# Merged transfers of the attention's key and value parts, side jobs at other groups, and Pool in the place of DVE for some of them

**Profile.** The page is one execution under the profiler, slowest core; times in us unless marked ns, Lnnn a source line. Parts: engine busy times, 40 slices in busy tenths (PEclk is TensorE's granted clock), DMA queues, the critical chain, the costliest instruction groups (busy, mean ns, idle before and its releaser), DMA issues.

```text
span 462.3 us, 7936 instructions
## 1 busy us (share of the span) xinstructions
PE 411.7 (89%) x2208; PEld 291.2 (63%) x2208; DVE 355.4 (77%) x923; ACT 318.5 (69%) x930; POOL 253.8 (55%) x277
## 2 busy tenths in 40 slices
PE   8978879899699889988679896897999999999995
PEld 6666757687587667655345444554567777788783
DVE  5768786877998869888948795598856798879763
ACT  4466559788678667776759696798984575686452
POOL 3303257888776777722534364444437874666663
PEclk9999998999999999999979897999999999999998
DMA  6830024374033144350332442621315343433640
GB/s 182 265 115 2 0 94 136 137 283 156 22 112 95 31 151 127 113 153 25 91 89 63 127 134 73 140 70 47 81 46 170 119 137 97 131 118 98 190 124 23
DMA packets 48170, 50.47 MB, mean 109 GB/s; under 512 B 6644, under 2 KB 34876, under 8 KB 48128
## 3 DMA queue, kind: packets, MB, share of 16 engines
q1 hardware_dynamic: 48128, 49.98, 36.0%
HBM read 43.00 MB, written 6.96 MB: 108 GB/s over the span
## 4 chain that ended last, share of the span: by engine, by line
PE 17%; POOL 11%; issue 7%; DVE 7%; ACT 7%; SPq 4%; DMA 3%; POOLq 0%; DVEq 0%
POOL hidl L512 10%; ACT EX L1240 5%; PE P L1590 4%; PE P L1607 4%; SPq L362 3%; DVE nm L955 3%; PE P L1597 3%; PE P L1316 2%; PE P L1318 1%; PE P L1317 1%; DMA attention_rows<-O 1%; PE P L1458 1%; DMA KS<-kv_parts 1%; DVE tmp L1024 1%; DMA kv_parts<-kvs 1%
## 5 line engine op out<-in xcount | busy, mean ns | idle before, releaser
L512 POOL TENSOR_TENSOR hidl<-tmp,hidh 128x512 fp32r<-128x512 f32 x116 | 149.3, 1298 | 66.0 <-ACT hidh L1181 60.7
L1240 ACT ACTIVATE EX<-P 128x256 f32<-128x256 f32 x256 | 95.5, 400 | 29.6 <-PE P L1597 29.3
L1181 ACT ACTIVATE hidh<-tmp 128x512 fp32r<-128x512 f32 (+1 forms) x116 | 73.3, 632 | 59.8 <-DVE tmp L920 29.1
L955 DVE TENSOR_REDUCE nm<-P 128x2 fp32r<-128x512 f32 x128 | 82.8, 680 | 29.3 <-PE P L1590 28.2
L1316 PE MATMUL P<-XH,WH 128*128 128x512 f32 x172 | 74.7, 434 | 4.9 <-DVE tmp L920 3.1
L556 POOL TENSOR_TENSOR qs<-qT,rz 128x128 f32<-128x128 f32 x64 | 25.7, 423 | 82.1 <-DVE rz L963 82.1
L1590 PE MATMUL P<-VS,KS 128*128 128x512 f32 x128 | 60.2, 470 | 10.1 <-DMA KS<-kv_parts 8.4
L1318 PE MATMUL P<-XL,WH 128*128 128x512 f32 x172 | 68.3, 397 | 0.0
L1317 PE MATMUL P<-XH,WL 128*128 128x512 f32 x172 | 67.9, 395 | 0.0
L920 DVE TENSOR_TENSOR tmp<-P,G 128x512 f32<-128x512 f32 x64 | 43.3, 685 | 19.6 <-issue 9.7
L1240 ACT ACTIVATION_READ_ACCUMULATOR EX<-P 128x1 f32 x256 | 57.4, 224 | 0.0
(11 more groups left out here) (144 smaller groups left out, 721.2 us busy)
## 6 DMA issues: line engine op xcount, KB each, us to landing
G<-gate_rows SPq DMA_DIRECT2D x56, 256.0 KB, 3.6
VS<-zero_rows SPq DMA_DIRECT2D x8, 512.0 KB, 5.3
kv_parts<-kvs SPq DMA_DIRECT2D x16, 256.0 KB, 2.9
VS<-kv_parts SPq DMA_DIRECT2D x96, 32.0 KB
KS<-kv_parts SPq DMA_DIRECT2D x96, 32.0 KB
G<-gate_rows SPq DMA_DIRECT2D x8, 224.0 KB, 3.0
G<-gate_rows SPq DMA_DIRECT2D x8, 192.0 KB, 3.3
G<-gate_rows SPq DMA_DIRECT2D x8, 160.0 KB, 3.4
```

Source lines behind the costliest of these rows:

```text
L512: nc.gpsimd.tensor_tensor(hidl[:, u % 4, :], source, hidh[:, u % 4, :].bitcast(fp32), ALU.subtract).then_inc(s["low_ready"], 1)
L955: v.tensor_reduce(nm1[:, k // UPG % 4, k % UPG, :], P[:, bank_s1(k), :].rearrange("p (j s) -> p j s", j=2), AX.X, ALU.max, negate=True).th ...
L1181: sc.activation(hidh[k, u % 4, :], source[k], ACT.Copy).then_inc(s["high_ready"], 1)
L1240: last = sc.activation(ex1(g, j)[:, h * S:(h + 1) * S], P[:, bank_s1(k), n * S:(n + 1) * S], ACT.Exp, accum_out=Z1[:, g % 4, j, h:h + 1])
```

**Old kernel.**

| | before |
|---|---|
| median time | 467.43 us |
| profiled execution, its time | 464.08 us |
| profiled execution, its span | 462.3 us |
| PE, DVE, ACT, POOL busy | 411.7, 355.4, 318.5, 253.8 us |
| stores of `kvs`: transfers, KB each | 16, 256.0 |
| loads of `VS` and of `KS`: transfers, KB each | 96 and 96, 32.0 |
| `VS<-zero_rows`: transfers, KB each, us to landing | 8, 512.0, 5.3 |
| write of the zeros issued, gate rows' write issued | 19.66 us, 27.33 us into the span |
| PE idle until `KS<-kv_parts` landed, longest two | 4.5 us, the two together 8.4 us |

**Reference program.**

```python
h = _layernorm(x) * (1 + ca) + sa
x = x + ga * _L1_attn_ref(h, ...)
def _L1_attn_ref(x, Wq, bq, Wk, bk, Wv, bv, temperature):      # b = 8, t = 256, d = 128, h = 16, dh = 8
    q = (x @ Wq + bq).reshape(b, h, dh, t)
    k = (x @ Wk + bk).reshape(b, h, dh, t)
    v = (x @ Wv + bv).reshape(b, h, dh, t)
    attn = softmax(jnp.einsum('bhdt,bhds->bhts', k, v) * temperature, axis=-1)
    return jnp.einsum('bhdt,bhts->bhds', q, attn).reshape(b, t, d)
```

**Change tried.** A tile's `kvs` is written by six transfers of 64 KB in place of one of 256 KB, with the doubled parts already doubled in the scratch tensor, whose fourth slot holds zeros that are written early in the kernel by four transfers of 512 KB. A batch is then loaded by five transfers (one for `KS`, four for `VS`) in place of 24. The two clearings of `KS` are gone; the gate rows wait for all writes of zeros. For tiles 8 to 15 Pool forms `kvs`, and Pool applies the layer norms of the last part before the attention and of the first two parts behind it. The bank of the projections comes free with `kvf` rather than `kvs`. Side jobs stand at other groups or units.

```diff
             sp.dma_start(scratch["zero"], WT[...]).then_inc(s["zeros_out"], 16)
+            for k in range(2):
+                for half in range(2):
+                    rows = scratch["kv"][k, half * TOK // 4:(half + 1) * TOK // 4, 3, :, :]
+                    sp.dma_start(rows.rearrange("(p n) h c -> p n (h c)", n=TOK // 4 // 128),
+                                 WT[...].rearrange("p (n s) -> p n s", s=S)).then_inc(s["zeros_out"], 16)
...
                     sp.wait_ge(s["kvs_ready"], t + 1)
-                    sp.dma_start(scratch["kv"][:, t * D:(t + 1) * D, :].rearrange("o p c -> p o c"),
-                                 kvs[:, t % KVR, :, :].bitcast(fp32)).then_inc(kv_out[t % KVR], 16)
-            def kv_load(b, heads=range(HPG)):
+                    for k, parts in enumerate(((0, 1, 0), (2, 2, 3))):
+                        for o, part in enumerate(parts):
+                            sp.dma_start(scratch["kv"][k, t * D // 2:(t + 1) * D // 2, o, :, :],
+                                         kvs[:, t % KVR, part, :].bitcast(fp32)).then_inc(kv_out[t % KVR], 16)
+            def kv_load(b):
...
-                for j in heads:
-                    for dst, parts in ((VS[:, b % 2, :, j, :], (0, 1, 0)), (KS[:, b % 2, :, :], (2, 2, 3))):
-                        for n, o in enumerate(parts):
-                            src = scratch["kv"][o, b * S:(b + 1) * S, :].rearrange(
-                                "(g j d h) c -> j d g (h c)", j=HPG, d=DH, h=2)[j]
-                            sp.dma_start(dst[32 * j + DH * n:32 * j + DH * n + DH].bitcast(fp32), src
-                                         ).then_inc(kv_in[b], 16)
+                keys, values = (scratch["kv"][k, b * S // 2:(b + 1) * S // 2, :, :, :].rearrange(
+                    "(g r) o h c -> (r o) g (h c)", g=GPB) for k in (1, 0))
+                sp.dma_start(KS[:, b % 2, :, :].bitcast(fp32), keys).then_inc(kv_in[b], 16)
+                for j in range(HPG):
+                    rows = slice(32 * j, 32 * j + 32)
+                    sp.dma_start(VS[rows, b % 2, :, j, :].bitcast(fp32), values[rows]).then_inc(kv_in[b], 16)
...
             load_experts_1(0)
-            kv_store(2)
+            kv_store(2, 0)
             kv_load(2)
+            kv_store(2, 1)
             attention_out(0)
             kv_load(3)
             attention_out(1)
+            kv_load(4)
             load_experts_1(1)
-            kv_load(4)
             attention_out(2)
             kv_store(3)
             kv_load(5)
             attention_out(3)
+            kv_load(6)
             load_experts_1(2)
-            kv_load(6)
...
 gpsimd:
+            def kv_parts(t):
+                pool.wait_ge(s["kvf_ready"], t + 1)
+                pool.wait_ge(kv_out[t % KVR], 96 * (t // KVR))
+                nc.gpsimd.tensor_copy(kvs[:, t % KVR, 0:4:2, :], kvf[:, t % 2, :, :]).then_inc(s["kvs_high"], 1)
+                pool.wait_ge(s["kvs_high"], t - 2 * TPP + 1)
+                nc.gpsimd.tensor_tensor(kvs[:, t % KVR, 1:4:2, :], kvf[:, t % 2, :, :],
+                                        kvs[:, t % KVR, 0:4:2, :].bitcast(fp32), ALU.subtract
+                                        ).then_inc(s["kvs_ready"], 1)
+            def ln_apply(k, p, half):
...
+                    last = nc.gpsimd.tensor_scalar(SC[:, t, :], X[:, t, :], mv[:, k, t, 0:1],
+                                                   rstd[:, k, t:t + 1], ALU.subtract, ALU.mult)
...
                 queries(g)
+                if g in (1, 2, 5, 6, 11, 12, 14, 15):
+                    kv_parts(2 * TPP + (1, 2, 5, 6, 11, 12, 14, 15).index(g))
+                if g in (6, 7):
+                    ln_apply(2, NP - 1, g - 6)
+                if g in (16, 17):
+                    ln_apply(3, 0, g - 16)
+                if g in (23, 24):
+                    ln_apply(3, 1, g - 23)
 vector:
             def gate_rows():
-                dve.wait_ge(s["zeros_out"], 16)
+                dve.wait_ge(s["zeros_out"], 80)
...
-                if g in (1, 2, 4, 5):
-                    kv_values((NP - 2) * TPP + (1, 2, 4, 5).index(g))
-                if g in (9, 11, 13, 15):
-                    kv_values((NP - 1) * TPP + g // 2 - 4)
+                tile_step(g, values_at[0::2], lambda t: kv_values(2 * t - 2 * TPP))
...
-                if g in (1, 2, 4, 5):
-                    kv_parts((NP - 2) * TPP + (1, 2, 4, 5).index(g))
-                if g in (10, 12, 14, 16):
-                    kv_parts((NP - 1) * TPP + g // 2 - 5)
...
-                if g == 5:
-                    ln_apply(2, NP - 1)
-                if g in (16, 17):
-                    ln_apply(3, 0, g - 16)
-                if g == 23:
-                    ln_apply(3, 1)
+                tile_step(g, values_at[1::2], lambda t: kv_values(2 * t - 2 * TPP + 1))
...
 tensor:
-                claim(bank_kv(n), "kvs_ready", 2 * n + 2)
+                claim(bank_kv(n), "kvf_ready", 2 * n + 2)
...
-                        if g == 2:
+                        if g in (0, 4):
+                            project_kv(2 * NP - 4 + g // 4)
+                        if g == 3:
                             tokens_back(0, NP - 1)
-                        if g == 6:
+                        if g in (10, 13):
+                            project_kv(2 * NP - 2 + g // 13)
+                        if g == 17:
+                            project_q(NP - 1)
+                        if g in (18, 26):
+                            transpose_tokens(3, g // 26, MISC)
+                        if g == 25:
+                            weights_back(1, 0)
+                    if i == 3:
+                        if g == 8:
                             transpose_tokens(2, NP - 1, MISC)
...
+                        if g in (19, 27):
+                            route(1, g // 27)
```

More of the change, by code:

```diff
@@ L173, in two_block_adaln @@
                  "y_sb", "z_ps", "z_read", "g_ps", "u_ps", "gact_ready", "u_read",
-                 "q1_ps", "q1_sb", "kv_ps",
+                 "q1_ps", "q1_sb", "kv_ps", "kvf_ready", "kvs_high",
                  "kvs_ready", "ident_round", "s1_ps", "nm1_ready", "f1_ps", "e1_ready", "rz_ready", "qs_ready", "c1_ps",
@@ L231, in gates_used @@
             return C0 * (q + 1) if q < NP * E else NP * E * C0 + q - NP * E + 1
-        N_CLEAR = 2 * GPB + 2
+        N_CLEAR = 2 * GPB
         N_LD = {"ld_c": 3, "ld_i": 1, "ld_mod0": 1, "ld_mod1": 1, "ld_b": 7, "ld_w0": 3, "ld_v0": 2, "ld_up0": 2, "ld_down0": 2, "ld_w1": 6, "ld_r1": 2}
@@ L277, in _ @@
             sp.dma_start(scratch["zero"], WT[:, :, :].rearrange("p r n -> p (r n)")).then_inc(s["zeros_out"], 16)
+            for k in range(2):
+                for half in range(2):
+                    rows = scratch["kv"][k, half * TOK // 4:(half + 1) * TOK // 4, 3, :, :]
+                    sp.dma_start(rows.rearrange("(p n) h c -> p n (h c)", n=TOK // 4 // 128),
+                                 WT[:, :, :].rearrange("p r n -> p (r n)").rearrange("p (n s) -> p n s", s=S)
+                                 ).then_inc(s["zeros_out"], 16)
             sp.wait_ge(s["rows_ready"], 1)
@@ L344, in kv_store @@
                     sp.wait_ge(s["kvs_ready"], t + 1)
-                    sp.dma_start(scratch["kv"][:, t * D:(t + 1) * D, :].rearrange("o p c -> p o c"),
-                                 kvs[:, t % KVR, :, :].bitcast(fp32)).then_inc(kv_out[t % KVR], 16)
-            def kv_load(b, heads=range(HPG)):
+                    for k, parts in enumerate(((0, 1, 0), (2, 2, 3))):
+                        for o, part in enumerate(parts):
+                            sp.dma_start(scratch["kv"][k, t * D // 2:(t + 1) * D // 2, o, :, :],
+                                         kvs[:, t % KVR, part, :].bitcast(fp32)
+                                         ).then_inc(kv_out[t % KVR], 16)
+            def kv_load(b):
                 for t in (TPB * b, TPB * b + 1):
-                    sp.wait_ge(kv_out[t % KVR], 16 * (t // KVR + 1))
+                    sp.wait_ge(kv_out[t % KVR], 96 * (t // KVR + 1))
                 if b < 2:
@@ L368, in kv_clear @@
                     sp.wait_ge(s["c0_read"], B)
[L369 to L373, removed]
+                    sp.wait_ge(s["zeros_out"], 80)
+                dst = VS[:, n // GPB, n % GPB, :, :].rearrange("p j s -> p (j s)")
                 sp.dma_start(dst.bitcast(fp32), scratch["zero"]).then_inc(s["kv_clear"], 16)
@@ L401, in _ @@
                         kv_clear(e - GR)
-                    if p == 1 and e < GR + 2:
-                        kv_clear(e + GR)
                     if p >= 2 and e == GR + 1:
@@ L560, in queries @@
                 last.then_inc(s["qs_ready"], 1)
+            def kv_parts(t):
[7 more added lines that the diff above has]
+            def ln_apply(k, p, half):
+                pool.wait_ge(s[f"rstd_ready{k}"], p + 1)
+                pool.wait_ge(s[f"xt_ps{k - 1}"], p + 1)
+                for t in tiles(p)[2 * half:2 * half + 2]:
```

(107 more changed lines are left out.)

**Outcome.** New time over old: 1.0084, so slower.

The changed kernel takes 470.41 us (median of 20 runs, 467.67 to 475.45) against 466.79 us (461.99 to 469.07) for the kernel before: 1.0084 times as long, with a 95% interval of 1.0059 to 1.0109; this ratio leaves out one slow run of the changed kernel, the one of 475.45 us. It is slower by 3.6 us. The profiled executions lie further apart (471.49 and 464.08 us, spans 469.7 and 462.3 us), since that of the kernel before is one of its faster ones and that of the changed kernel one of its slower ones; so places in the two traces show where the time goes, and the medians how much of it is real.

A forecast was written before the change was run, and what follows sets the result against it. No engine was taken to bound the second attention throughout; PE starves between level stretches, worst from SyncE's one queue. Gains 5 + 2.2 + 3 + 4 less 2 made about 12 us: 455 us, between 446 and 462 us.

The forecast's parts named there:

- The hole at 225 us: Second attention, batch 2's loads issued behind stores of tiles 8 to 11: would vanish, gaining 5 us idle PE, 2.2 us slow clock.
- The stores of tiles 12 to 15: Ahead of batch 5's load on SyncE: growing from 4 issues to 24, 8 us, giving back most of the shorter load's saving.
- the second hole: Smaller stretch of starving PE at 275 to 285 us, before batch 5: counted as 3 us gained, clock included.
- DVE would be relieved of 11 us: Second attention: DVE loses about 11 us of work, a third may show, with other side jobs' places 4 us; Pool idle enough.
- The gate rows would cost DVE 2 us: Early on, the gate rows wait for four more 512 KB writes of zeros; DVE may stand 2 us there.
- The strongest way to a slower time: Small stores delay gate loads and batches 5 to 7, Pool's work delays queries: about 473 us; chance of slower 0.05.

**Why the prediction was wrong.**

Forecast were 455 us and faster; the kernel before took 466.8 us and the changed one 470.4 us, 0.84% more. The main cause of the measured time is the issuing of the stores, six a tile in place of one, at 0.60 us of SyncE's time each: with two transfers a tile in their place, and nothing else undone, the kernel took 461.15 us, 9.3 us less than the changed one and 1.3% faster than the kernel before (0.9870, 0.9833 to 0.9907). The second cause is the write of four times 512 KB of zeros ahead of the gate rows: with those writes moved behind the weights' loads and out of the gate rows' wait, and nothing else undone, the kernel took 465.7 us, about 5 us less, and was no slower than the kernel before (0.9976, 0.9952 to 1.0000). Either removal alone ends the slowdown. In the traces the early shift is what remains as a loss, since the second attention, which was to bring the gain, took 142.0 us against 141.6 us before.

- **The hole at 225 us would vanish, worth 5 us and 2.2 us of slow clock.** The load of batch 2 did come out of the way, PE's wait for it falling from 4.55 to 1.54 us. But a few groups later PE stood 3.96 us for a layer norm on Pool, and over that stretch the granted clock was 0.69. The cause named was right, and part of the gain stayed until later: counted from the end of the experts, PE came to batch 4 8.6 us earlier than before.
- **The stores of tiles 12 to 15 would take 8 us to issue, at the old spacing of 0.34 us, with 3 us gained at the second hole.** This term was mis-sized, and with it the sign of the second hole: the stores took 16.2 us, and the stretch from batch 4 to batch 5 grew from 19.7 to 28.5 us in place of shrinking. The spacing was read from loads; a store took a median of 0.43 us already in the trace of the kernel before, and the new ones take 0.60 us. With two transfers a tile that stretch took 21.4 us and the kernel 461.15 us; with six whose rows are evenly spaced, at 0.43 us each, the kernel took 461.71 us.
- **DVE would be relieved of 11 us, a third of which, 4 us, would show, and Pool was idle enough.** DVE was relieved: it was busy 111.0 us in the attention before and 99.6 us after. The rest of this step failed in kind. Pool's share of busy time said nothing of the order in which it works: a norm stands behind a group's queries, the parts of a tile and the root that it multiplies by, takes 0.79 us a tile where DVE had a median of 0.35 us, and PE's transpose, in order ahead of the scores, waits for it: 9.3 us of idle PE. Putting the norms back on DVE alone bought nothing (470.12 us), since the late load of batch 5 then held PE for 9.89 us.
- **The gate rows would cost DVE 2 us.** The right mechanism, too small: they started 4.4 us later, and the first expert product 6.2 us later in the trace. In whole executions it is 2.4 us (the writes added to the kernel before: 469.33 us) to 5 us (taken out of the changed one). The experts' stage, 124.1 us before and 125.1 us after, gave nothing back.
- **The strongest way to a slower time was stores that hold up SyncE, and added work on Pool that delays the queries, to about 473 us.** The stores did hold up SyncE, and this was the largest cost. Pool's added work cost time through the norms that the transposes wait for, not through queries. Gate loads that come late in the experts are not seen as more than the 1.0 us by which that stage grew. This way had been given a chance of 0.05.

That the gain was there to be had is shown: with the zeros later, the norms on DVE and two stores a tile, the kernel took 447.61 us (0.9584, 0.9551 to 0.9617), its attention 124.9 us, 16.7 us less than before, where the forecast had counted 14.2 us of gain (5, 2.2, 3 and 4). This is a measurement of timing, not a better kernel: its stores, like those of the two kernels with other stores above, leave the parts in another order, so that the attention works on other values. Open is why the early cost measures 5 us in one direction and 2.4 us in the other, and how the gain from the merged loads and that from the side jobs' new places divide, as neither was run alone.

**What to carry to other kernels.**

Count for an in-order queue both sides of a merge: each issue at the price of transfers of the same direction and address pattern, since 19 fewer small loads a batch were paid for with 10 more stores that cost twice as much each (0.60 for 0.30 us). Before work goes to an idle engine, ask who waits for it in order, and behind what it will stand; and where two waits end within a few microseconds of each other, removing one can show nothing until the other is gone. Here the norms back on DVE gave 0.3 us alone; together with fewer stores and later zeros, some 7 us came on top of what the three had given one by one. Ask of setup work that fills memory early whether it reads a buffer that the main path will write again; here the gate rows started 4.4 us late behind such writes.

**What the runs showed of the hardware.**

- SyncE spent a median of 0.43 us on issuing a store of 64 KB with 128 evenly spaced rows of 512 bytes, and as much on one of 256 KB; with the rows in pairs (64 rows of two) it was 0.60 us. Loads of 32 KB took 0.30 us, those of 128 KB 0.43 us and those of 512 KB 0.40 us. The Trainium skill, page "DMA: Bandwidth & Descriptors", section "Bandwidth", states the rule that transfers under 64 KB are dominated by their descriptors; these stores stand at that size and do not test it. What held the queue here was the issuing, as the time of one store did not grow with four times the bytes.
- A subtract-and-scale of 128x128 with one tensor as its input took Pool 0.79 us and DVE a median of 0.35 us, 2.3 times as long; the subtraction of two tensors of 128x256 took 0.73 us and a median of 0.57 us, 1.3 times. The Trainium skill, page "GPSIMD Engine Reference", section "4.1 Engine selection", has it the other way round, about twice as slow with two inputs and near the full rate with one; at these sizes the measurement decides against it.
- In each new hole of the attention the granted clock was 0.67 to 0.74 in stretches in which PE had idled 4 to 9 us, so part of each ran at 1.2 in place of 2.4 GHz. Over the whole attention it was 0.94 before, 0.90 after, 0.95 with two stores a tile and 0.97 with all three edits. So part of what a wait cost was paid as a slower clock around it.
